# All q, k, v projections made in the route stage, zero fill moved into attention, row maxima 1.5 sets ahead

## The edit

The route stage now loads the projection weights, splits them and the transposed rows into two parts for fp32r products, and makes every q, k unit (512 columns, 2 x 3 fp32r products) and every v unit (plain float32) between the node decisions. ScalarE and VectorE write the float16 parts there, and the route stage stores them and v to DRAM. The attention stage has no projection left among its extras and no GpSimd split; GpSimd copies v into place once a batch. The zero fill is issued from ScalarE's queue when attention starts. The row products run 24 steps ahead where it was 32, and the transposed maxima ("shift") come at step 12 where it was step 6.

```diff
+AHEAD = 8
+SHIFT_STEP = 12
-QK_PLACES = {s: ((s - 1, 13), (s - 1, 14), (s - 1, 15), (s, 0), (s, 1), (s, 2), (s, 3), (s, 4)) for s in (3, 5, 7)}
-QK_PLACES[1] = ((0, 14), (0, 15), (1, 0), (1, 1), (1, 2), (1, 3), (1, 4), (1, 7))
-V_PLACES = ((7, 10), (7, 12), (7, 13), (7, 14), (7, 15), (0, 0), (0, 1), (0, 2))
-QW = 256
...
 def route_stage
+    QK_UNITS, V_UNITS, TURN_UNITS = 2 * TILES * NCH, TT // 2, 2 * KC      # 16, 4, 4; four banks in turn
@@ sync
-                nc.sync.dma_start(scratch["xnT"][b], xnT[:, b % 2]).then_inc(xnT_out[b % 2], 16)
-                for rows in fills[b * share:(b + 1) * share]:
-                    nc.sync.dma_start(rows.rearrange("(t p) d -> p t d", p=P), zeros).then_inc(zero_stored, 16)
+                for u in range(NCH - 1, QK_UNITS, NCH):
+                    wait_unit(sp, dve_read, "qk", b, u)
...
+                    nc.sync.dma_start(scratch["split"][b * TILES + t, a].rearrange("s p t -> p s t"), parts[:, n]
+                                      ).then_inc(parts_out[n], 16)
+                wait_unit(sp, act_read, "v", b, V_UNITS - 1)
+                nc.sync.dma_start(scratch["v"][b], vrows[:, b % 2]).then_inc(vrows_out[b % 2], 16)
@@ tensor
+            def project_qk(b, u):
+                if u == 0:
+                    wait_unit(pe, dve_read, "turn", b, TURN_UNITS - 1)
+                t, a, c = u // NCH // 2, u // NCH % 2, u % NCH
+                at = take("qk", b, u)
+                cols = slice(c * CH, (c + 1) * CH)
+                for k in range(KC):
+                    last = split_matmul(nc, at, wqk_parts, np.s_[:, t, k, a, :], xn_parts, np.s_[:, b % 2, k, cols],
+                                        k == 0, k == KC - 1)
+                last.then_inc(unit_full, 1)
+
+            def project_v(b, u):
+                at = take("v", b, u)
+                for n in range(2):
+                    tt = 2 * u + n
+                    for k in range(KC):
+                        last = nc.tensor.matmul(at[:, n * DIM:(n + 1) * DIM], xnT[:, b % 2, k, tt * P:(tt + 1) * P],
+                                                wv[:, k, :], start=k == 0, stop=k == KC - 1)
+                last.then_inc(unit_full, 1)
...
             for b in range(BATCH):
                 node_scores(b)
+                for u in range(4):
+                    project_qk(b, u)
                 select(b)
+                for u in range(4, 8):
+                    project_qk(b, u)
                 count_tiles(b)
                 if b + 1 < BATCH:
                     turn(b + 1)
+                    for u in range(8, 16):
+                        project_qk(b, u)
+                    for u in range(V_UNITS):
+                        project_v(b, u)
@@ scalar
+                    nc.scalar.activation(xnT[:, b % 2, k, cols], unit_bank("turn", b, u), ACT.Copy)
+                    nc.scalar.activation(xn_parts.hi[:, b % 2, k, cols], unit_bank("turn", b, u), ACT.Copy
+                                         ).then_inc(act_read, 1)
...
+                nc.scalar.activation(parts[:, p % SPLIT_RING, 0, cols], unit_bank("qk", b, u), ACT.Identity,
+                                     scale=lift[:, t, a:a + 1]).then_inc(act_read, 1)
@@ vector
+                nc.vector.scalar_tensor_tensor(parts[:, n, 1, cols], unit_bank("qk", b, u), lift[:, t, a:a + 1],
+                                               parts[:, n, 0, cols], ALU.mult, ALU.subtract).then_inc(dve_read, 1)
...
 def attention_stage
     def extras(s, step, tail):
-        if (s, step) in V_PLACES and not (tail and s == PER_BATCH - 1):
-            at.append(("v", V_PLACES.index((s, step))))
-        odd = s // 2 * 2 + 1
-        if (s, step) in QK_PLACES[odd] and not (tail and odd >= PER_BATCH - 3):
-            at.append(("qk", QK_PLACES[odd].index((s, step))))
-        if step == 6 and not (tail and s == PER_BATCH - 1):
+        if step == SHIFT_STEP and not (tail and s == PER_BATCH - 1):
             at.append(("shift", 0))
+    def row_target(s, step):
+        ahead = step + AHEAD
+        return s + 1 + ahead // STEPS, ahead % STEPS * 4
-    PROLOGUE = [("qk", 0, n) for n in range(QK_UNITS)] + [("v", 0, n) for n in range(TT - V_LAST)] + \
-        [("max", 0, n) for n in range(MAXIMA // 2)] + [("qk", 1, n) for n in range(QK_UNITS)] + \
-        [("max", 0, n) for n in range(MAXIMA // 2, MAXIMA)] + \
-        [("max", 1, n) for n in range(MAXIMA // 4)] + [("shift", 0, 0)] + \
-        [("max", 1, n) for n in range(MAXIMA // 4, MAXIMA)]
+    PROLOGUE = [("max", 0, n) for n in range(MAXIMA)] + [("max", 1, n) for n in range(2 * AHEAD)] + \
+        [("shift", 0, 0)] + [("max", 1, n) for n in range(2 * AHEAD, 4 * AHEAD)]
@@ scalar
+            load_parts(nc.scalar, 0, 1)
+            act.wait_ge(no_rows_ready, 1)
+            for g in range(FILLS):
+                rows_of = scratch["sorted_x"][GROUP_T * P * g:GROUP_T * P * (g + 1)]
+                nc.scalar.dma_start(rows_of.rearrange("(t p) d -> p t d", p=P), no_rows).then_inc(zero_stored, 16)
@@ gpsimd
-                nc.gpsimd.tensor_tensor(split[:, a, 0, cols], rest[:, a, cols], zeros[:, 0:CH], ALU.add
-                                        ).then_inc(pchain, 1)
-                nc.gpsimd.tensor_tensor(split[:, a, 1, cols], rest[:, a, cols], split[:, a, 0, cols],
-                                        ALU.subtract).then_inc(split_ready, 1)
+            def make_v(b):
+                pool.wait_ge(v_in, 16 * (b + 1))
+                for t in range(TT):
+                    nc.gpsimd.tensor_copy(vaug[:, b % 2, t, :, 0:HD], vrows[:, t].rearrange("p (h d) -> p h d", h=HEADS)
+                                          ).then_inc(v_made, 1)
+                            pool.wait_ge(zero_stored, 16 * FILLS)        # before the first scatter
```

More of the change, by code:

```diff
@@ L204, in route_stage, with unit_bank, wait_unit, pair @@
     N_CONST = 10
+    QK_UNITS, V_UNITS, TURN_UNITS = 2 * TILES * NCH, TT // 2, 2 * KC
+    units = [("turn", 0, u) for u in range(TURN_UNITS)]
+    for b in range(BATCH):
+        units += [("qk", b, u) for u in range(QK_UNITS // 2)]
+        if b + 1 < BATCH:
+            units += [("turn", b + 1, u) for u in range(TURN_UNITS)]
+        units += [("qk", b, u) for u in range(QK_UNITS // 2, QK_UNITS)]
+        units += [("v", b, u) for u in range(V_UNITS)]
+    unit_at = {unit: k for k, unit in enumerate(units)}
+    dve_count = [0]
+    for kind, _, _ in units:
+        dve_count.append(dve_count[-1] + (kind != "v"))
+    def unit_bank(kind, b, u):
+        return bank(unit_at[kind, b, u] % UNIT_RING)
+    def wait_unit(eng, sem, kind, b, u):
+        k = unit_at[kind, b, u]
+        eng.wait_ge(sem, dve_count[k + 1] if sem is dve_read else k + 1)
+    def pair(b, u):
+        return b * (QK_UNITS // NCH) + u // NCH
     with nc.Block() as block:
@@ L209, in _, with load_x @@
         def _(sp):
-            for b in range(2):
-                nc.sync.dma_start(xrow[:, TT * b:TT * b + TT], x[b].rearrange("(t p) d -> p t d", p=P)).then_inc(x_in[b], 16)
+            def load_x(b):
+                nc.sync.dma_start(xrow[:, b % XROWS], x[b].rearrange("(t p) d -> p t d", p=P)).then_inc(x_in[b % XROWS], 16)
+            load_x(0)
+            nc.sync.dma_start(weightsT, w["weightsT"]).then_inc(weightsT_in, 16)
+            load_x(1)
             for dst, name in ((nodeT, "nodeT"), (nodeb[0:NFFF * NODES], "nodeb"), (off_count, "off_count"),
@@ L243, in _, with take @@
         def _(pe):
+            def take(kind, b, u):
+                k = unit_at[kind, b, u] - UNIT_RING
+                if k >= 0:
+                    pe.wait_ge(act_read, k + 1)
+                    pe.wait_ge(dve_read, dve_count[k + 1])
+                return unit_bank(kind, b, u)
             def turn(b):
                 pe.wait_ge(xn_ready, TT * b + TT)
[L247 to L255, removed]
+                for u in range(TURN_UNITS):
+                    k, half = u // 2, u % 2
+                    at = take("turn", b, u)
+                    for q in range(4):
+                        last = nc.tensor.transpose(at[:, q * P:(q + 1) * P],
+                                                   xrow[:, b % XROWS, 4 * half + q, k * P:(k + 1) * P], ident)
+                    last.then_inc(unit_full, 1)
             def node_scores(b):
-                pe.wait_ge(turned_act, 2 * b + 2)
-                pe.wait_ge(turned_dve, 2 * b + 2)
+                wait_unit(pe, act_read, "turn", b, TURN_UNITS - 1)
                 for c in range(NCH):
@@ L284, in count_tiles, with count_leaves, first_tiles, rank @@
                 last.then_inc(tile_counts, 1)
[L286 to L307, removed]
+            def count_leaves():
+                pe.wait_ge(per_tile_ready, 1)
+                nc.tensor.matmul(bank(4)[0:NLEAF, 0:1], per_tile[0:TOK_TILES], ones[0:TOK_TILES, 0:1], start=True, stop=True
+                                 ).then_inc(count_full, 1)
+            def first_tiles():
+                pe.wait_ge(need_ready, 1)
```

(203 more changed lines are left out.)

586 lines of the change are left out of this document (247 added, 339 removed).

## What the kernel has to compute

```python
xn = layernorm(x)
Q, K = xn @ Wq, xn @ Wk            # 256 x 512, 16 heads of 2 x 16 columns
V = xn @ Wv                        # 256 x 256, 16 heads of 16
attn = softmax(Q1 K1^T / 4) - lamb * softmax(Q2 K2^T / 4)
a = layernorm((attn @ V) @ Wo) * gamma + beta
# three trees: 4 levels of node decisions pick one of 16 leaves for a token
q, k, v = (leaf_mlp(xn, tree) for tree in trees)
f = softmax(q k^T / 16) @ v        # per batch, 1024 x 1024
out = x + a + f
```

## Baseline

| | before |
|---|---|
| median of 3 runs | 4168.43 us |
| profiled execution, its own time | 4171.66 us |
| span of the profile | 4169.9 us, granted TensorE clock 0.957 |
| route stage, until its last VectorE row | 0 to about 202 us |
| from there to the first exponential of attention | to 335.9 us |
| attention, first to last exponential | 335.9 to 3353.8 us |
| leaf and mix | 3358 to 4170 us |
| busy: TensorE, VectorE, ScalarE, GpSimd | 92, 74, 67, 33% |

### Its profile

One profiled execution on the slowest core, in us unless ns is written; L12 is line 12 of the kernel. 1 busy time (PEld: TensorE's weight loads), 2 busy tenths in 40 slices (PEclk: granted clock), 3 DMA queues, 4 the chain that ended last, 5 costly groups with the idle time before them and its releaser, 6 DMA issues. The chain is left out here.

```text
span 4169.9 us, 64447 instructions
## 1 busy us (share of the span) xinstructions
PE 3830.6 (92%) x23970; PEld 1535.5 (37%) x23970; DVE 3086.6 (74%) x5439; ACT 2806.2 (67%) x3377; POOL 1360.7 (33%) x1708
## 2 busy tenths in 40 slices
PE   3479999999999999999999999999999849979999
PEld 2123223322322232233223222322332226568888
DVE  3468898899888888988998889889889513444454
ACT  0016888788878888887888788888878936622221
POOL 4211522232234214213321342142133247763420
PEclk8668999999999999999999999999999979989999
DMA  9620111111111111111111111111111049842320
GB/s 323 235 73 28 54 62 49 37 62 37 52 37 57 41 42 58 65 43 40 58 37 52 37 57 48 46 54 59 42 42 47 26 168 344 259 134 69 102 81 21
DMA packets 224698, 330.94 MB, mean 79 GB/s; under 512 B 29297, under 2 KB 165236, under 8 KB 219780
## 3 DMA queue, kind: packets, MB, share of 16 engines
q1 hardware_dynamic: 205956, 276.47, 20.3%
q0 software_dynamic: 18432, 50.36, 3.7%
HBM read 169.34 MB, written 156.34 MB: 78 GB/s over the span
## 5 line engine op out<-in xcount | busy, mean ns | idle before, releaser
L1503 DVE TENSOR_REDUCE arena<-psum 128x1 f32<-128x512 f32 x4096 | 2590.1, 682 | 409.1 <-PE psum L1086 375.2
L1316 ACT ACTIVATE arena<-psum,arena 128x1024 f32<-128x1024 f32 x2048 | 2160.2, 1110 | 241.0 <-PE psum L1124 204.3
L1086 PE MATMUL psum<-arena 48*128 48x512 f16 x4096 | 1374.1, 393 | 78.5 <-DVE arena L1503 25.0
L1140 PE MATMUL psum<-arena 128*32 128x512 f32 x8200 | 1100.7, 609 | 1.4 <-ACT arena L1240 0.7
L1086 PEld LDWEIGHTS psum<-arena 48*128 48x128 f16 x4096 | 322.0, 93 | 1651.5 <-DVE arena L1503 1200.4
L1124 PE MATMUL psum<-arena 50*128 50x512 f16 x4096 | 877.0, 383 | 15.8 <-ACT arena L1316 11.1
L1370 POOL TENSOR_TENSOR arena<-arena 128x16 f32<-128x16 f32 x129 | 28.5, 221 | 1682.0 <-DVE arena L1513 1682.0
L1072 PE MATMUL psum<-arena 128*128 128x256 f32 x1024 | 288.6, 407 | 10.9 <-DVE arena L1503 10.9
L749 ACT ACTIVATE mix_arena<-psum,mix_arena 128x1024 f32<-128x1024 f32 x64 | 71.3, 1114 | 329.0 <-DVE mix_arena L769 329.0
L1350 POOL TENSOR_TENSOR arena<-arena 128x512 f16<-128x512 f32 x128 | 148.1, 1157 | 360.7 <-ACT arena L1248 360.7
L1140 PEld LDWEIGHTS psum<-arena 128*32 128x32 f32 x8200 | 162.0, 108 | 266.7 <-issue 265.2
(11 more groups left out here) (160 smaller groups left out, 3015.2 us busy)
## 6 DMA issues: line engine op xcount, KB each, us to landing
arena<-scratch_split SPq DMA_DIRECT2D x768, 64.0 KB, 2.2
scratch_split<-arena SPq DMA_DIRECT2D x64, 512.0 KB, 3.6
scratch_sorted_x<-route_arena SPq DMA_DIRECT2D x60, 512.0 KB, 8.0
leaf_arena<-scratch_sorted_x SPq DMA_DIRECT2D x60, 512.0 KB, 5.3
scratch_sorted_y<-leaf_arena SPq DMA_DIRECT2D x60, 512.0 KB, 3.9
leaf_arena<-in_leafw SPq DMA_DIRECT2D x3, 5128.0 KB, 17.9
arena<-in_x SPq DMA_DIRECT2D x18, 512.0 KB, 4.0
scratch_sum<-arena SPq DMA_DIRECT2D x18, 512.0 KB, 3.0
```

The source lines that it names most:

```text
L1086: nc.tensor.matmul(aux_bank[bank], ring[at, slot, 0, m, qt * P:(qt + 1) * P], ring[at, slot, 1, m, c * CH:(c + 1) * CH], start=True, stop=True
L1140: last = nc.tensor.matmul(value_bank[32 * j:32 * j + 32, :], vaug[:, kt, 2 * (s % PER_BATCH) + j % 2, :], prob[:, step % 2, j, :], start=k ...
L1316: nc.scalar.activation(prob[:, step % 2, 2 * h:2 * h + 2, :], score[:, 2 * h:2 * h + 2, :], ACT.Exp, scale=exp_scale[:, s % 2, s // 2:s // ...
L1503: nc.vector.tensor_reduce(halfmax[:, odd, 2 * m + h, qt, c:c + 1], aux_bank[bank], AX.X, ALU.max).then_inc(bank_used[bank], 1)
```

## Measured

New time over old: 0.9772, so faster.

| | before | after |
|---|---|---|
| median | 4168.52 us | 4073.74 us (4069.5 to 4075.49, 4 runs) |
| ratio | | 0.9772, 95% interval 0.976 to 0.9784: 95 us faster |
| span of the profiled execution, granted clock | 4169.9 us, 0.957 | 4070.5 us, 0.965 |

A forecast was written before the change was run, and what follows sets the result against it. The prediction took TensorE's in-order queue to pace attention steps with projection units, and TensorE's 300 us to fill the new route stage. Its terms, 142 - 45 - 254 + 3 = -154 us, gave 4015 us, range 3965 to 4080.

The forecast's parts named there:

- Three terms: Attention loop -254 us and +3 at its end, route stage +142 us, stretch between the stages -45 us.
- The loop: Attention loop: 240 q, k and 59 v units at 0.85 us leave, -254 us; row products add about 3.
- The shorter lead of the row maxima: Before the loop: 96 row maxima at about 0.62 us instead of 128, within the 75 us expected there.
- the cost of more rows: End of the attention loop: row products that used to be ready before it add about 3 us.
- The route stage: Route stage: projections give TensorE 300 us to do; end at 345 us where it was about 203, +142 us.
- the old work: Route stage: TensorE's earlier busy time of 81 us, some 60 at full clock, counted in the 300 us.
- the strongest way to the other side: Route stage: clock stays at 0.6 to 0.7, 300 us become about 500, time near 4210 us; slower given 0.04.
- The sorting behind it: End of the route stage: 10 to 15 us of sorting left behind TensorE's work.
- DMA, 0.81 busy: Route stage before the change: DMA, 0.81 busy, set the length, with TensorE busy for only 81 us.
- Between the stages: Route end to loop: 133 us become 88, 75 plus some 13 for zero fill sharing DMA and ScalarE's queue; -45 us.

## Looking back

### Why the prediction was right, and which terms were mis-sized

The forecast was 4015 us with a range of 3965 to 4080; it was 4073.74, 6 us inside the upper end. The direction and the mechanism held, and the gain was 95 us where 154 were forecast. Three terms were each too hopeful, by 16, 14 and 26 us, and nothing of that size fell the other way, so the time stayed inside the range only narrowly. The main cause of the outcome: taking 299 projection units out of a loop in which TensorE works through its queue in order shortened the loop by 235 us. The same projections raised TensorE's work in the route stage from some 80 busy us to 298 and lengthened that stage by 156 us; it could take them in for less than the loop paid because TensorE had been idle for 100 of its 180 us there, at a granted clock of 0.71.

- **The loop: 299 units at 0.85 us, less 3, forecast 251 us, measured 235.** The price was read from two paces in the trace, 3.34 us for a step with a unit and 2.49 without. With 240 dummy units of the size of a q, k unit (two float32 products of 256 columns and one ScalarE read) put back at the old places, and nothing else, the kernel took 4267.93 us and the loop grew by 197.3 us: 0.82 us each, of the 1.06 us that such a unit keeps TensorE between two other products. At that price 299 units are 246 us, the 59 v units taken to cost what the others do, which no run tested. The shorter lead of the row maxima puts 8 steps' rows back into the loop, which took 2 to 10 us of it where only that was changed. Together this is 236 to 244 us where 235 were measured; the 1 to 9 us between them stay unexplained. The GpSimd splits and the round trip of their stores, also gone from the loop, had no price that shows beside this. What was mis-sized is small: one pair of steps priced all units, and the cost of more rows was set at 3 us.
- **The route stage: forecast to end at 345 us, measured 358.** TensorE's work was forecast at 300 us and measured at 298, but partly by luck: the 768 fp32r products were priced at 0.247 us each, from a group of twelve whose first one starts slowly, and followed each other at 0.229, 176 us where 189 stood; so the v products and the old work came to some 122 us where 112 stood. The clock was the strongest way to the other side (0.6 to 0.7, time near 4210 us); it was 0.98 from 31 to 351 us, with TensorE busy 93% of that stretch, while the old stage had 0.71 with TensorE busy 80 of 180 us. The term that the sum put at nothing is TensorE's idle time in between, 22 us in all, of which 14.0 us were waits for VectorE to empty a bank. The sorting behind it took 7 us where 10 to 15 were set. With one fp32r product instead of three, a saving of 118 us on paper, the kernel took 4005.3 us and the stage shortened by 66 us only: TensorE then waited 26.4 us for VectorE to empty banks, and its clock was 0.90. The forecast also said that DMA, 0.81 busy, had set the length of the old stage. That reading was wrong, though the sum did not use it: the old stage repeated every 20.35 us in a ring of compute, with GpSimd's normalization (9.63 us a batch) as its longest part, and with the zero fill put back into the new stage the kernel took 4028.39 us, the same as with the fill in the attention loop.
- **Between the stages: forecast 88 us, measured 115.** This is the term with the largest miss. The prediction gave 75 us to the loads and 96 row maxima, and 13 us to the zero fill because it shares the DMA engines and ScalarE's queue. The first part was fair: with the fill taken out of the way the stretch took 71 us. The second was 44 us: ScalarE was held for 96.67 us by issuing 60 stores in a row, 1.46 us each in the median, and its first exponential stood behind them. Issued one per step inside the loop, the same 60 stores cost nothing, and the kernel took 4028.4 us; issued in the route stage, where the DMA engines had become half idle, it took the same 4028.4 us.
- **The shorter lead of the row maxima** was put at 32 rows of 0.62 us, 20 us, saved ahead of the loop. In this kernel only half of them were earned there, since the loop's start waited for ScalarE: with the longer lead put back it came 9.8 us later, the loop was 2.1 us shorter, and the median was 4073.74 us again. With the fill out of the way the longer lead moved the start by 20.7 us and cost 9 to 12 us in all.

The Trainium skill says on its page "DMA: Bandwidth & Descriptors", section "Issuing engines are not separate DMA queues", that DMAs from ScalarE and SyncE run on the same 16 engines, and that issuing from several engines saves only the issue time, "which is usually small relative to the DMA itself". The first half fits this trace: with the fill on ScalarE's queue the engines moved 325 GB/s in the stretch between the stages and were busy all the time. The second holds for one store by these rows, 1.46 us in the median to issue beside 7.4 us until it landed, but not for 60 in a row: issuing them took 96.67 us, as long as the engines needed for their 31 MB at 325 GB/s. And the issue time is what counted, as it stood ahead of the first exponential.

### What to carry to other kernels

Where an engine's queue is in order and its loop is paced by another engine, work put into the queue can cost the loop most of its length although the engine has waits (0.82 of 1.06 us here): price it by the pace of steps with and without it, not by busy shares. Work moved to a stage that leaves the engine idle is not free there either; compare the new busy sum with the stage's length, and then ask which engine comes next. Full DMA engines do not show that a stage waits for them: look for the wait. A burst of large stores should not be issued by an engine that has compute work behind it: spread the issues over its steps, or give them to a queue that only moves data; either gave back 45 us here.

### What the runs showed of the hardware

- The issue of a 512 KB store took ScalarE's queue 0.37 us with one store every 2.5 us, and then ran beside an exponential at no cost; it took 1.46 us in the median, 4.7 at most, when 60 stood in a row, and the engine's next table load waited for the last of them.
- A stall that stands in both kernels was not looked for: VectorE's tensor_scalar of 128x4 in the group statistics, 18 in all, took up to 1.57 us after the change (1.63 before). Nine of them began while GpSimd ran a 128x1024 float32 operation and took 1.47 to 1.57 us; the nine with nothing on GpSimd took 0.17. TensorE then waited 2.81 us for VectorE, and right behind that wait its granted clock was lower, 0.66 from 1617.5 to 1619 us and 0.50, the lower of its two levels, to 1621 us, as these rows of the kernel after show (a timeline, then windows with the busy time of PE, PEld, DVE, ACT and POOL, PEclk, DMA share, GB/s):

```profile
1614.93 1.89 POOL L1765 TENSOR_TENSOR arena<-arena 128x1024 f32<-128x1024 f32 x1
1615.29 1.57 DVE L1748 TENSOR_SCALAR arena<-arena 128x4 f32<-128x4 f32 x1
1616.77 3.67 DVE L1616 TENSOR_REDUCE arena<-psum 128x1 f32<-128x512 f32 x6
...
1617.51 0.39 PE L1282 MATMUL psum<-arena 48*128 48x512 f16 x1 [2.81 <-DVE arena L1616]
...
1614.70:1617.50 2.80, 0.00 (x0) 0.00 (x0) 2.73 (x8) 0.00 (x0) 2.64 (x3) 1.00 0.51 137
1617.50:1619.00 1.50, 1.50 (x7) 0.43 (x7) 1.50 (x3) 0.79 (x1) 1.42 (x2) 0.66 0.52 145
1619.00:1621.00 2.00, 2.00 (x10) 0.20 (x8) 1.44 (x3) 1.33 (x2) 2.00 (x1) 0.50 0.12 33
1622.00:1630.00 8.00, 7.60 (x52) 1.51 (x49) 7.99 (x14) 6.89 (x7) 7.01 (x5) 1.00 0.09 33
```

The Trainium skill, page "SBUF — State Buffer", section "SBUF: two separate sides", describes a port pair that VectorE and GpSimd share as an exclusive lock, held for a whole instruction. The rows agree: in all nine cases the VectorE operation ends 0.03 us after the GpSimd operation does. No run here took the GpSimd work away, so the cause is argued and not shown.
